# A DLRM kernel on one core: the first half of the tower ahead of the last block's transpose

## The chip, the core and the metric

The kernel runs on one core of one Trainium2 chip. The metric is the device time of one execution in microseconds (us), the median of several runs; less is better. All instructions of each engine stand in program order: the kernel is written engine by engine, with semaphores between them, and no scheduler reorders anything.

## What is computed

For 1024 samples, 32 embedding rows of 32 numbers each are gathered, one from each of 32 tables. A compressed interaction network of two layers runs over them, then a tower of three dense layers. Cut to what matters:

```python
e = jnp.stack([tbl_0[ids[:, 0]], ..., tbl_31[ids[:, 31]]], axis=1)    # 1024 x 32 fields x 32 dims
x0 = prev = e
for W in (filter_0, filter_1):                                       # 1024 x 128, then 4096 x 128
    z = jnp.einsum('bhd,bmd->bhmd', x0, prev).reshape(b, h * m, d)
    prev = relu(jnp.einsum('bpd,pn->bnd', z, W))
    outs.append(prev)
z = jnp.sum(jnp.concatenate(outs, axis=1), axis=-1)                  # 1024 x 256
h = jnp.concatenate([z, dense_ctx], axis=1)                          # 1024 x 272
h = jnp.maximum(h @ W_top1 + b_top1, 0.0)                            # 512 wide
h = jnp.maximum(h @ W_top2 + b_top2, 0.0)                            # 256 wide
y = h @ W_top3                                                       # 1024 x 1
```

All of it is in fp32; the products of the second layer are made of three matmuls of high and low parts.

## The kernel before

The batch is cut into 8 blocks of 128 samples. A slot g is one block at one of the 32 dims, so there are 256 slots (`SLOTS`), and four slots make a tile t. For each slot TensorE (PE) multiplies the relu of the first layer (`p_hi`, `p_lo`) by the second filter, 8 banks of 512 columns, each with three matmuls (`product`, L505 to L507). The result of a bank must still be scaled by the embedding of its fields and summed over the fields. Four of the eight banks go to ScalarE (ACT), which scales them (`scale_bank`, L305) so that GpSimd (POOL) can add them up (`fold_products`, L216 to L224); the other four go to VectorE (DVE), which scales and adds in one step (`multiply_add`, L427, 16 steps a slot), then merges two chains (L433) and adds the relu to the block's sum over the dims (`sum2`, L446).

PE makes the four ACT banks two slots ahead (`A_LEAD`), in a ring of three PSUM banks from `A_AT` = 2 (`for_act`); the DVE banks go through a ring of three from `D_AT` = 5 (`for_dve`), each waiting until DVE has read the bank that it overwrites (semaphore `mac`). Bank 0 is for the first layer and for transposes, bank 1 for the ends of DVE's chains. In the last two slots, 254 and 255, no ACT banks are left to make.

When a block's 32 slots are done, `turn_sum2` (L527) transposes the block's sums on PE, and ACT copies them to `sums` (`take_sum2`, L312); POOL folds the first layer's sums into the other half of `sums` (`fold_sum1`, L230 and L233).

At the end stands the tower. The batch is taken in two halves of 512 samples, four blocks each. For each half the first layer has four groups o of 128 outputs, each of three matmuls into one PSUM bank: the dense context (L572, fp32r), then the two halves of `sums` (L573, L574, fp32, two instructions of 512 columns each). ACT takes each with bias and Relu into `hidden` (L350). The second layer is two outputs by four matmuls for each half (L579), with Relu into `hidden2` (L355), the third two matmuls for each half into one row (L585), copied to `y` (L359). Semaphore `t_mm` counts PE's groups, `t_act` ACT's. Before, PE's order is: last products, transpose of the last block, all eight first groups, both second layers, both third layers. The first group waits for the transpose's copy, since one wait covers all blocks.

Of the kernel before, what the change touches and what calls it, by code (L numbers as in the profile page):

```python
# [10 lines left out]
ACT = mybir.ActivationFunctionType  # L11

P = 128
# [5 lines left out]
BLOCKS = BATCH // P  # L19
D_TILE = 4  # L20
COLS = D_TILE * P
T_BLOCK = DIM // D_TILE
TILES = BLOCKS * T_BLOCK
SLOTS = TILES * D_TILE
# [4 lines left out]
A_BANKS = 4  # L29
D_BANKS = BANKS - A_BANKS  # L30
A_LEAD = 2
# [12 lines left out]
L1_BANK, T_BANK = 0, 1  # L44
A_RING, A_AT = 3, 2
D_RING, D_AT = 3, 5


def build_dlrm(nc, ctx_t, ids, tables, w_top1, b_top1, w_top2, b_top2, w_top3, filt0, filt0_t, filt1, ident, out):
    es = ExitStack()  # L50
    with es:
# [28 lines left out]
        sums = sb("sums", [P, 2, BATCH], F32)  # L80
        bias1 = sb("bias1", [P, TOP1 // P], F32)
        bias2 = sb("bias2", [P, TOP2 // P], F32)
        w3 = sb("w3", [P, TOP2 // P], F32)
        t1_w = sb("t1_w", [P, 2, TOP1], F32)
        t2_w = sb("t2_w", [P, 4, TOP2], F32)
        ctx_in = sb("ctx_in", [96, 2, COLS], F32)
        wc_in = sb("wc_in", [96, TOP1], F32)
        ctx_hhl = sb("ctx_hhl", [96, 2, COLS], F32R)
        wc_lhh = sb("wc_lhh", [96, TOP1], F32R)
        y = sb("y", [1, BATCH], F32)  # L90
# [3 lines left out]
        hidden = [x_flat[:, 2048 * n:2048 * (n + 1)] for n in range(2)]  # L94
# [14 lines left out]
        small_in = sem("small_in")  # L109
# [146 lines left out]
        def _(act):  # L256
# [53 lines left out]
            def take_sum2(k):  # L310
                act.wait_ge(s2_turned, k + 1)
                nc.scalar.activation(sums[:, 1, k * P:(k + 1) * P], s2_ps, ACT.Copy).then_inc(s2_taken, 1)  # L312
# [13 lines left out]
            for g in range(SLOTS):  # L326
# [14 lines left out]
                        half_high(t + 2)  # L341
                if dd == 3 and t % T_BLOCK == T_BLOCK - 4 and t + 4 < TILES:
                    order_by_dim(block_of(t + 4))
            take_sum2(BLOCKS - 1)

            act.wait_ge(small_in, 16 * 5)
            for half in range(2):
                for o in range(4):
                    act.wait_ge(t_mm, 4 * half + o + 1)
                    nc.scalar.activation(hidden[half][:, o * COLS:(o + 1) * COLS], ps[:, 4 * half + o, :],  # L350
                                         ACT.Relu, bias=bias1[:, o:o + 1]).then_inc(t_act, 1)
            for half in range(2):
                for o in range(2):
                    act.wait_ge(t_mm, 8 + 2 * half + o + 1)
                    nc.scalar.activation(hidden2[half][:, o, :], ps[:, 2 * half + o, :],  # L355
                                         ACT.Relu, bias=bias2[:, o:o + 1]).then_inc(t_act, 1)
            for half in range(2):
                act.wait_ge(t_mm, 12 + half + 1)
                nc.scalar.activation(y[0:1, half * COLS:(half + 1) * COLS], ps[0:1, 4 + half, :],  # L359
                                     ACT.Copy).then_inc(t_act, 1)  # L360

        @block.vector
# [114 lines left out]
        @block.tensor  # L477
        def _(pe):
            def turn_x(t):

                k, d = block_of(t), D_TILE * (t % T_BLOCK)
                if t % T_BLOCK == 0:
                    pe.wait_ge(emb_by_dim, k + 1)
                if t >= 1:
                    pe.wait_ge(x_taken, t)
                if t >= 3:
                    pe.wait_ge(sum1_done, t - 1)
                nc.tensor.transpose(xt_ps, emb_df[:, k % 2, d:d + D_TILE, :].rearrange("p d f -> p (d f)"),  # L488
                                    eye[:]).then_inc(x_turned, 1)

            def l1_full(t, n):
                if n == 0:
                    pe.wait_ge(w0_ready, 1)
                    pe.wait_ge(z1_ready, Z1_OPS * (t + 1))
                nc.tensor.matmul(ps[:, L1_BANK, :], w0_in[:, 0, n, :], z1[:, n, :], start=(n == 0), stop=False)  # L495

            def l1_half(t):
                pe.wait_ge(half_lo, t + 1)
                nc.tensor.matmul(ps[:, L1_BANK, :], w0_lhh[:], half_hl[:], start=False, stop=True).then_inc(l1_done, 1)  # L499

            def product(g, c, bank):

                t, cols = g // D_TILE, slice((g % D_TILE) * P, (g % D_TILE + 1) * P)
                to = ps[:, bank, :]
                nc.tensor.matmul(to, p_hi[:, t % 2, cols], w1_lo[:, c, :], start=True, stop=False)  # L505
                nc.tensor.matmul(to, p_hi[:, t % 2, cols], w1_hi[:, c, :], start=False, stop=False)  # L506
                return nc.tensor.matmul(to, p_lo[:, t % 2, cols], w1_hi[:, c, :], start=False, stop=True)  # L507

            def for_act(g, c):
                n = A_BANKS * g + c  # L510
                if g % D_TILE == 0 and c == 0:
                    pe.wait_ge(p_lo_ready, g // D_TILE + 1)
                if n >= A_RING:
                    pe.wait_ge(a_taken, n - A_RING + 1)
                product(g, c, A_AT + n % A_RING).then_inc(ya_ready, 1)

            def for_dve(g, c):
                n = D_BANKS * g + c
                if n >= D_RING:
                    pe.wait_ge(mac, H_BANK * (n - D_RING + 1))  # L520
                product(g, A_BANKS + c, D_AT + n % D_RING).then_inc(yd_ready, 1)

            def turn_sum2(k):
                pe.wait_ge(summed, BLOCK_SLOTS * (k + 1))
                pe.wait_ge(x_taken, min(T_BLOCK * (k + 1) + 4, TILES))
                pe.wait_ge(sum1_done, min(T_BLOCK * (k + 1) + 2, TILES))
                nc.tensor.transpose(s2_ps, sum2_rows[:, k % 2, :], eye[:]).then_inc(s2_turned, 1)  # L527

            pe.wait_ge(eye_in, 16)
            for t in range(3):  # L530
                turn_x(t)
            for n in range(SHIFTS):
                l1_full(0, n)
            pe.wait_ge(w0_lo_ready, 1)
            l1_half(0)
            pe.wait_ge(w1_lo_ready, 1)
            for g in range(A_LEAD):
                for c in range(A_BANKS):
                    for_act(g, c)
            l1_full(1, 0)  # L540
            l1_full(1, 1)
            for g in range(SLOTS):
                t, dd = g // D_TILE, g % D_TILE
                for c in range(A_BANKS):
                    if g + A_LEAD < SLOTS:
                        for_act(g + A_LEAD, c)
                    for_dve(g, c)

                    if dd == 0 and t + 1 < TILES:
                        if c < 2:  # L550
                            l1_full(t + 1, 2 + c)
                        elif c == 2:
                            l1_half(t + 1)
                    if dd == 1 and c == 2:
                        if t + 3 < TILES:
                            turn_x(t + 3)
                        if t % T_BLOCK == 0 and t:
                            turn_sum2(block_of(t) - 1)
                    if dd == 3 and c >= 2 and t + 2 < TILES:
                        l1_full(t + 2, c - 2)  # L560
            turn_sum2(BLOCKS - 1)

            pe.wait_ge(small_in, 16 * 5)
            pe.wait_ge(ctx_lo, 2)
            pe.wait_ge(sum1_folded, 2 * BLOCKS)
            pe.wait_ge(s2_taken, BLOCKS)
            for half in range(2):
                c = slice(half * COLS, (half + 1) * COLS)
                for o in range(4):
                    n = slice(o * P, (o + 1) * P)  # L570
                    to = ps[:, 4 * half + o, :]
                    nc.tensor.matmul(to, wc_lhh[:, n], ctx_hhl[:, half, :], start=True, stop=False)  # L572
                    nc.tensor.matmul(to, t1_w[:, 0, n], sums[:, 0, c], start=False, stop=False)  # L573
                    nc.tensor.matmul(to, t1_w[:, 1, n], sums[:, 1, c], start=False, stop=True).then_inc(t_mm, 1)  # L574
            for half in range(2):
                pe.wait_ge(t_act, 4 * (half + 1))
                for o in range(2):
                    for k in range(4):
                        last = nc.tensor.matmul(ps[:, 2 * half + o, :], t2_w[:, k, o * P:(o + 1) * P],  # L579
                                                hidden[half][:, k * COLS:(k + 1) * COLS], start=(k == 0), stop=(k == 3))  # L580
                    last.then_inc(t_mm, 1)
            for half in range(2):
                pe.wait_ge(t_act, 8 + 2 * (half + 1))
                for k in range(2):
                    last = nc.tensor.matmul(ps[0:1, 4 + half, :], w3[:, k:k + 1], hidden2[half][:, k, :],  # L585
                                            start=(k == 0), stop=(k == 1))
                last.then_inc(t_mm, 1)


# [37 lines left out]
```

## Time and profile before

| | |
|---|---|
| median of 3 runs | 1876.88 us (1875.71 to 1877.93) |
| the profiled execution | 1877.48 us, span 1875.7 us |
| TensorE's mean granted clock | 0.995 of 2.4 GHz |
| PE busy | 1736.5 us (93%) |
| DVE busy | 1535.6 us (82%) |
| ACT busy | 1285.4 us (69%) |
| POOL busy | 1399.2 us (75%) |

The span is the time from the first to the last instruction; the execution's own time is 1.8 us longer. A granted clock of 1.00 is the 2.4 GHz level, 0.50 the 1.2 GHz level. PEld is TensorE's loading of weights, which lies beside its matmuls. Matmuls are pipelined: the record of one is longer than the step from its start to the next one's.

### The profile page before, as it was taken

What the parts mean: (1) busy time and instruction counts of PE and PEld (TensorE: products, weight loads), DVE (VectorE), ACT (ScalarE), POOL (GpSimd) and SP (SyncE); (2) the same over time, 40 slices, a digit from 0 to 9 for tenths busy, and PEclk for the clock granted to TensorE, in tenths of its full rate; (3) what the DMA queues carried; (4) which work ended last, traced back from release to release, by engine and by line L of the source; (5) the groups of instructions that cost most, each with busy time, mean ns of one, the idle gap of its engine ahead of it and who ended that gap; (6) DMA issues with size and microseconds to landing.
All of it is one profiled execution on the core that took longest, in us unless ns stands there. A gap on an engine that the chain in (4) does not pass through costs nothing.

```text
span 1875.7 us, 27920 instructions
## 1 busy us (share of the span) xinstructions
PE 1736.5 (93%) x6872; PEld 1268.9 (68%) x6872; DVE 1535.6 (82%) x5127; ACT 1285.4 (69%) x4387; POOL 1399.2 (75%) x1044
## 2 busy tenths in 40 slices
PE   0389999999999999999999999999999999999998
PEld 0167777777777777777777777777777777777773
DVE  1169888888988898898888888888988898888881
ACT  1167777777777777677777777777777777777772
POOL 7079978777887887787788778877877876666670
PEclk9989999999999999999999999999999999999999
DMA  3222122122212221221221122222221211111100
GB/s 103 72 70 63 59 70 65 58 65 70 57 61 68 67 61 60 70 60 61 66 71 54 61 70 67 59 62 71 60 60 66 70 55 58 68 60 59 60 1 0
DMA packets 85190, 115.19 MB, mean 61 GB/s; under 512 B 16065, under 2 KB 37185, under 8 KB 84898
## 3 DMA queue, kind: packets, MB, share of 16 engines
q1 hardware_dynamic: 76834, 109.20, 16.7%
q0 software_dynamic: 8192, 4.21, 2.9%
q8 instruction: 54, 0.88, 0.2%
q14 instruction: 110, 0.90, 0.1%
HBM read 104.96 MB, written 8.39 MB: 60 GB/s over the span
## 4 chain that ended last, share of the span: by engine, by line
PE 81%; DVE 10%; issue 3%; POOL 2%; DMA 1%; SPq 1%; ACT 0%; DVEq 0%; POOLq 0%
PE ps L505 23%; PE ps L507 22%; PE ps L506 21%; PE ps L495 12%; DVE acc L427 7%; POOL emb L209 2%; DVE sum_wide L411 2%; PE ps L488 1%; PE ps L499 1%; DMA x_rep<-x_by_field 1%; PE ps L579 1%; DVE sum_rows L446 1%; SPq L196 1%; DMA x_by_field<-x_t 0%; SPq L186 0%
## 5 line engine op out<-in xcount | busy, mean ns | idle before, releaser
L305 ACT ACTIVATE scaled<-ps,emb 128x128 f32<-128x128 f32 x4096 | 1144.2, 373 | 289.3 <-PE ps L507 285.5
L427 DVE SCALAR_TENSOR_TENSOR acc<-ps,emb,acc 128x128 f32<-128x128 f32 x3328 | 954.9, 345 | 173.1 <-PE ps L507 170.5
L505 PE MATMUL ps<-w_lo,p_hi 128*128 128x512 f32 x2048 | 923.2, 451 | 10.5 <-ACT scaled L305 7.1
L216 POOL TENSOR_TENSOR scaled<-scaled 128x1024 f32<-128x1024 f32 x256 | 614.6, 2401 | 343.5 <-ACT scaled L305 342.4
L507 PE MATMUL ps<-w_hi,p_lo 128*128 128x512 f32 x2048 | 802.2, 392 | 0.0
L506 PE MATMUL ps<-w_hi,p_hi 128*128 128x512 f32 x2048 | 801.7, 391 | 0.0
L505 PEld LDWEIGHTS ps<-w_lo,p_hi 128*128 128x128 f32 x2048 | 386.8, 189 | 195.0 <-issue 62.5
L506 PEld LDWEIGHTS ps<-w_hi,p_hi 128*128 128x128 f32 x2048 | 385.6, 188 | 123.5 <-issue 60.5
L507 PEld LDWEIGHTS ps<-w_hi,p_lo 128*128 128x128 f32 x2048 | 384.6, 188 | 84.6
L219 POOL TENSOR_TENSOR scaled<-scaled 128x512 f32<-128x512 f32 x256 | 331.4, 1295 | 20.1
L209 POOL DMA_INDIRECT emb<-table,ids_sb x256 | 254.3, 993 | 48.7 <-issue 19.2
L495 PE MATMUL ps<-z,w_in 128*128 128x512 f32 x512 | 265.6, 602 | 26.1 <-DVE z L389 26.1
L389 DVE TENSOR_TENSOR z<-ps,x_rep 128x512 f32<-128x512 f32 (+1 forms) x320 | 217.7, 682 | 60.3 <-ACT ps L285 60.3
L224 POOL TENSOR_TENSOR fold<-scaled 128x256 f32<-128x256 f32 x256 | 189.5, 740 | 20.1
L427 DVE SCALAR_TENSOR_TENSOR acc<-ps,emb,fold 128x128 f32<-128x128 f32 x512 | 155.3, 345 | 43.8 <-PE ps L507 39.8
L291 ACT ACTIVATE half_hl<-z 96x512 fp32r<-96x512 f32 x64 | 40.5, 633 | 151.2 <-DVE z L389 151.2
L495 PEld LDWEIGHTS ps<-z,w_in 128*128 128x128 f32 x512 | 98.3, 192 | 51.6 <-issue 30.5
L488 PE MATMUL ps<-eye,emb_df 128*128 128x128 f32 x64 | 19.7, 308 | 93.9 <-ACT emb_df L269 50.5
L427 DVE SCALAR_TENSOR_TENSOR ps<-ps,emb,acc 128x128 f32<-128x128 f32 x256 | 89.6, 350 | 0.0
L488 PEld LDWEIGHTS ps<-eye,emb_df 128*128 128x128 f32 x64 | 9.0, 141 | 118.4 <-issue 117.1
L433 DVE TENSOR_TENSOR ps<-ps,acc 128x128 f32<-128x128 f32 x256 | 74.0, 289 | 0.0
L446 DVE SCALAR_TENSOR_TENSOR sum_rows<-ps,sum_rows 128x128 f32<-128x128 f32 x248 | 70.0, 282 | 0.0
(45 smaller groups left out, 391.3 us busy)
## 6 DMA issues: line engine op xcount, KB each, us to landing
x_rep<-x_by_field SPq DMA_DIRECT2D x320, 256.0 KB
x_rep<-x_by_field SPq DMA_DIRECT2D x64, 192.0 KB
x_by_field<-x_t SPq DMA_DIRECT2D x512, 16.0 KB
emb<-table,ids_sb POOLq DMA_INDIRECT x256, 4.9
scaled<-filt SPq DMA_DIRECT2D x1, 2048.0 KB, 10.0
t_w<-w_top SPq DMA_DIRECT2D x2, 512.0 KB, 10.2
w_in<-filt SPq DMA_DIRECT2D x1, 320.0 KB, 3.3
w_in<-filt_t SPq DMA_DIRECT2D x1, 320.0 KB, 3.6
```

The source lines that it names most:

```text
L209: nc.gpsimd.indirect_dma_start(emb[:, k % 3, f, :], None, tables[f], bass.IndirectOffsetOnAxis(ids_sb[:, k, f:f + 1].bitcast(U32), 0)).the ...
L216: nc.gpsimd.tensor_tensor(scaled[:, s, 0:8, :], scaled[:, s, 0:8, :], scaled[:, s, 8:16, :], ALU.add).then_inc(halved, 1)
L219: nc.gpsimd.tensor_tensor(scaled[:, s, 0:4, :], scaled[:, s, 0:4, :], scaled[:, s, 4:8, :], ALU.add).then_inc(halved, 1)
L224: nc.gpsimd.tensor_tensor(fold[:, s, :, :], scaled[:, s, 0:2, :], scaled[:, s, 2:4, :], ALU.add).then_inc(folded, 1)
L305: one = nc.scalar.activation(scaled[:, g % 3, H_BANK * c + j, :], ps[:, A_AT + n % A_RING, j * N2:(j + 1) * N2], ACT.Copy, scale=field_sca ...
L389: nc.vector.tensor_tensor(z1[rows, n, :], ps[rows, L1_BANK, :], x_rep[rows, t % 2, 1 + n, :], ALU.mult).then_inc(z1_ready, 1)
L427: nc.vector.scalar_tensor_tensor(to, ps[:, D_AT + n % D_RING, j * N2:(j + 1) * N2], field_scalar(g, H_BANK * (A_BANKS + c) + j), before, A ...
L446: nc.vector.scalar_tensor_tensor(rows, chains_end(g), 0.0, rows, ALU.max, ALU.add).then_inc(summed, 1)
L495: nc.tensor.matmul(ps[:, L1_BANK, :], w0_in[:, 0, n, :], z1[:, n, :], start=(n == 0), stop=False)
L505: nc.tensor.matmul(to, p_hi[:, t % 2, cols], w1_lo[:, c, :], start=True, stop=False)
L506: nc.tensor.matmul(to, p_hi[:, t % 2, cols], w1_hi[:, c, :], start=False, stop=False)
L507: return nc.tensor.matmul(to, p_lo[:, t % 2, cols], w1_hi[:, c, :], start=False, stop=True)
```

## The change

The first layer of the tower becomes a function `t1(half, o)` on PE, and the groups of the first half, which need only blocks 0 to 3, are issued earlier: t1(0, 0) behind the products of slot 254, t1(0, 1) behind those of slot 255, t1(0, 2) and t1(0, 3) behind the loop, all ahead of the transpose of the last block's sums. They use the three banks of the ACT ring, which has no more products by then. Behind the transpose PE's order is t2(0), t1(1, 0) to t1(1, 3), t2(1), t3(0), t3(1); ACT's order follows it. The counts on `t_act` and `t_mm` change accordingly, and the second and third layers use other PSUM banks. The diff, in its core:

```diff
--- before.py
+++ after.py
@@ -44,6 +44,7 @@
 L1_BANK, T_BANK = 0, 1
 A_RING, A_AT = 3, 2
 D_RING, D_AT = 3, 5
+Y_BANKS = (D_AT + 2, A_AT)
 
 
 def build_dlrm(nc, ctx_t, ids, tables, w_top1, b_top1, w_top2, b_top2, w_top3, filt0, filt0_t, filt1, ident, out):
@@ -341,22 +342,29 @@
                         half_high(t + 2)
                 if dd == 3 and t % T_BLOCK == T_BLOCK - 4 and t + 4 < TILES:
                     order_by_dim(block_of(t + 4))
+
+            def relu_t1(half, o):
+                act.wait_ge(t_mm, 6 * half + o + 1)
+                nc.scalar.activation(hidden[half][:, o * COLS:(o + 1) * COLS], ps[:, A_AT + o % A_RING, :],
+                                     ACT.Relu, bias=bias1[:, o:o + 1]).then_inc(t_act, 1)
+
+            def relu_t2(half):
+                for o in range(2):
+                    act.wait_ge(t_mm, 6 * half + 4 + o + 1)
+                    nc.scalar.activation(hidden2[half][:, o, :], ps[:, D_AT + o, :],
+                                         ACT.Relu, bias=bias2[:, o:o + 1]).then_inc(t_act, 1)
+
+            act.wait_ge(small_in, 16 * 5)
+            for o in range(4):
+                relu_t1(0, o)
             take_sum2(BLOCKS - 1)
-
-            act.wait_ge(small_in, 16 * 5)
-            for half in range(2):
-                for o in range(4):
-                    act.wait_ge(t_mm, 4 * half + o + 1)
-                    nc.scalar.activation(hidden[half][:, o * COLS:(o + 1) * COLS], ps[:, 4 * half + o, :],
-                                         ACT.Relu, bias=bias1[:, o:o + 1]).then_inc(t_act, 1)
-            for half in range(2):
-                for o in range(2):
-                    act.wait_ge(t_mm, 8 + 2 * half + o + 1)
-                    nc.scalar.activation(hidden2[half][:, o, :], ps[:, 2 * half + o, :],
-                                         ACT.Relu, bias=bias2[:, o:o + 1]).then_inc(t_act, 1)
+            relu_t2(0)
+            for o in range(4):
+                relu_t1(1, o)
+            relu_t2(1)
             for half in range(2):
                 act.wait_ge(t_mm, 12 + half + 1)
-                nc.scalar.activation(y[0:1, half * COLS:(half + 1) * COLS], ps[0:1, 4 + half, :],
+                nc.scalar.activation(y[0:1, half * COLS:(half + 1) * COLS], ps[0:1, Y_BANKS[half], :],
                                      ACT.Copy).then_inc(t_act, 1)
 
         @block.vector
@@ -520,6 +528,23 @@
                     pe.wait_ge(mac, H_BANK * (n - D_RING + 1))
                 product(g, A_BANKS + c, D_AT + n % D_RING).then_inc(yd_ready, 1)
 
+            def t1(half, o):
+
+                c, n = slice(half * COLS, (half + 1) * COLS), slice(o * P, (o + 1) * P)
+                if o == 0:
+                    pe.wait_ge(sum1_folded, BLOCKS * (half + 1))
+                    pe.wait_ge(s2_taken, BLOCKS // 2 * (half + 1))
+                if half == 0 and o == 0:
+                    pe.wait_ge(small_in, 16 * 5)
+                    pe.wait_ge(ctx_lo, 2)
+                    pe.wait_ge(a_taken, A_BANKS * SLOTS)
+                elif o >= A_RING:
+                    pe.wait_ge(t_act, 6 * half + o - A_RING + 1)
+                to = ps[:, A_AT + o % A_RING, :]
+                nc.tensor.matmul(to, wc_lhh[:, n], ctx_hhl[:, half, :], start=True, stop=False)
+                nc.tensor.matmul(to, t1_w[:, 0, n], sums[:, 0, c], start=False, stop=False)
+                nc.tensor.matmul(to, t1_w[:, 1, n], sums[:, 1, c], start=False, stop=True).then_inc(t_mm, 1)
+
             def turn_sum2(k):
                 pe.wait_ge(summed, BLOCK_SLOTS * (k + 1))
                 pe.wait_ge(x_taken, min(T_BLOCK * (k + 1) + 4, TILES))
@@ -558,33 +583,35 @@
                             turn_sum2(block_of(t) - 1)
                     if dd == 3 and c >= 2 and t + 2 < TILES:
                         l1_full(t + 2, c - 2)
+                    if g >= SLOTS - A_LEAD and c == 3:
+                        t1(0, g - (SLOTS - A_LEAD))
+            t1(0, 2)
+            t1(0, 3)
             turn_sum2(BLOCKS - 1)
 
-            pe.wait_ge(small_in, 16 * 5)
-            pe.wait_ge(ctx_lo, 2)
-            pe.wait_ge(sum1_folded, 2 * BLOCKS)
-            pe.wait_ge(s2_taken, BLOCKS)
-            for half in range(2):
-                c = slice(half * COLS, (half + 1) * COLS)
-                for o in range(4):
-                    n = slice(o * P, (o + 1) * P)
-                    to = ps[:, 4 * half + o, :]
-                    nc.tensor.matmul(to, wc_lhh[:, n], ctx_hhl[:, half, :], start=True, stop=False)
-                    nc.tensor.matmul(to, t1_w[:, 0, n], sums[:, 0, c], start=False, stop=False)
-                    nc.tensor.matmul(to, t1_w[:, 1, n], sums[:, 1, c], start=False, stop=True).then_inc(t_mm, 1)
-            for half in range(2):
-                pe.wait_ge(t_act, 4 * (half + 1))
+            def t2(half):
+                pe.wait_ge(t_act, 4 if half == 0 else 10)
                 for o in range(2):
                     for k in range(4):
-                        last = nc.tensor.matmul(ps[:, 2 * half + o, :], t2_w[:, k, o * P:(o + 1) * P],
+                        last = nc.tensor.matmul(ps[:, D_AT + o, :], t2_w[:, k, o * P:(o + 1) * P],
                                                 hidden[half][:, k * COLS:(k + 1) * COLS], start=(k == 0), stop=(k == 3))
                     last.then_inc(t_mm, 1)
-            for half in range(2):
-                pe.wait_ge(t_act, 8 + 2 * (half + 1))
+
+            def t3(half):
+                if half:
+                    pe.wait_ge(t_act, 12)
                 for k in range(2):
-                    last = nc.tensor.matmul(ps[0:1, 4 + half, :], w3[:, k:k + 1], hidden2[half][:, k, :],
+                    last = nc.tensor.matmul(ps[0:1, Y_BANKS[half], :], w3[:, k:k + 1], hidden2[half][:, k, :],
                                             start=(k == 0), stop=(k == 1))
                 last.then_inc(t_mm, 1)
+
+            pe.wait_ge(merged, SLOTS)
+            t2(0)
+            for o in range(4):
+                t1(1, o)
+            t2(1)
+            t3(0)
+            t3(1)
 
 
 def kernel(**inputs):
```

What this does to the order of the instructions, at three places (names: `w_lo` and `w_hi` are the parts of the second filter, `wc_lhh` and `ctx_hhl` the context's weights and data, `t_w` the tower's weights, `x_rep` the buffer in which `hidden` lies, `z` that of `hidden2`, `scaled` ACT's scaled products).

PE before, from the last bank of slot 255 into the tower:

```order
L505 MATMUL ps<-w_lo,p_hi 128x512 [waits mac]
L506 MATMUL ps<-w_hi,p_hi 128x512
L507 MATMUL ps<-w_hi,p_lo 128x512
L527 MATMUL ps<-eye,sum_rows 128x128 [waits sum1_done,x_taken,summed]
L572 MATMUL ps<-ctx_hhl,wc_lhh 128x512 [waits sum1_folded,s2_taken,ctx_lo,small_in]
L573 MATMUL ps<-sums,t_w 128x512
L574 MATMUL ps<-sums,t_w 128x512
```

Here the transpose stands ahead of every tower group, and the first group asks for the copy behind it (`s2_taken`).

PE in the changed kernel, from the last bank of slot 254 to the first of slot 255:

```order
L513 MATMUL ps<-w_lo,p_hi 128x512 [waits mac]
L514 MATMUL ps<-w_hi,p_hi 128x512
L515 MATMUL ps<-w_hi,p_lo 128x512
L544 MATMUL ps<-ctx_hhl,wc_lhh 128x512 [waits ctx_lo,small_in,a_taken,s2_taken,sum1_folded]
L545 MATMUL ps<-sums,t_w 128x512
L546 MATMUL ps<-sums,t_w 128x512
L513 MATMUL ps<-w_lo,p_hi 128x512 [waits mac]
```

The first tower group now stands between the products of the last two slots, ahead of all of slot 255.

PE in the changed kernel, from the group t1(0, 3) past the transpose to t1(1, 0):

```order
L544 MATMUL ps<-ctx_hhl,wc_lhh 128x512 [waits t_act]
L545 MATMUL ps<-sums,t_w 128x512
L546 MATMUL ps<-sums,t_w 128x512
L552 MATMUL ps<-eye,sum_rows 128x128 [waits sum1_done,x_taken,summed]
L596 MATMUL ps<-x_rep,t_w 128x512 [waits t_act,merged]
L596 MATMUL ps<-x_rep,t_w 128x512 x7
L544 MATMUL ps<-ctx_hhl,wc_lhh 128x512 [waits s2_taken,sum1_folded]
L545 MATMUL ps<-sums,t_w 128x512
```

The transpose stands behind the four groups of the first half, and the wait for its copy (`s2_taken`) behind the first half's second layer.

ACT before, from its last scaling to the end:

```order
L305 ACTIVATE scaled<-ps,emb 128x128 x3
L312 ACTIVATE sums<-ps 128x128 [waits s2_turned]
L350 ACTIVATE x_rep<-ps,bias 128x512 [waits t_mm,small_in]
L350 ACTIVATE x_rep<-ps,bias 128x512 [waits t_mm] x7
L355 ACTIVATE z<-ps,bias 128x512 [waits t_mm] x4
L359 ACTIVATE y<-ps 1x512 [waits t_mm] x2
```

Here the copy comes first, and all eight Relus of the first layer stand in one row.

ACT in the changed kernel, the same stretch:

```order
L306 ACTIVATE scaled<-ps,emb 128x128 x3
L348 ACTIVATE x_rep<-ps,bias 128x512 [waits t_mm,small_in]
L348 ACTIVATE x_rep<-ps,bias 128x512 [waits t_mm] x3
L313 ACTIVATE sums<-ps 128x128 [waits s2_turned]
L354 ACTIVATE z<-ps,bias 128x512 [waits t_mm] x2
L348 ACTIVATE x_rep<-ps,bias 128x512 [waits t_mm] x4
L354 ACTIVATE z<-ps,bias 128x512 [waits t_mm] x2
L367 ACTIVATE y<-ps 1x512 [waits t_mm] x2
```

The copy of the last block's sums stands behind the four Relus of the first half, and the second layer's Relus between the two halves of the first.

## Rows read from the trace of the kernel before

**Rows 1.** Table of stretches: length, busy us of each engine (instructions), granted clock, DMA.

```profile
1700.00:1800.00 100.00, 98.60 (x395) 72.66 (x394) 87.91 (x298) 71.74 (x251) 65.10 (x46) 1.00 0.14 49
...
1826.20:1837.10 10.90, 7.00 (x24) 3.67 (x23) 10.79 (x42) 0.48 (x2) 5.56 (x5) 0.94 0.01 2
1837.10:1842.50 5.40, 4.91 (x8) 2.40 (x9) 0.00 (x0) 0.43 (x2) 0.00 (x0) 0.50 0.00 0
```

**Rows 2.** Chain that ended last, in order of time: start us, us, what.

```profile
1836.79 0.30 DVE sum_rows L446
...
1837.13 0.49 PE ps L527
...
1837.64 0.29 ACT sums L312
1837.93 0.14 issue
1838.07 0.77 PE ps L572
...
1842.25 0.43 PE ps L572
...
1844.41 0.24 PE ps L572
...
1856.14 13.73 PE ps L579 x32
1869.87 3.54 PE ps L585 x8
...
1873.43 0.59 ACT y L359
```

**Rows 3.** Timeline of PE: start us, us, instruction, [idle before, releaser].

```profile
1826.02 0.39 PE L505 MATMUL ps<-w_lo,p_hi 128*128 128x512 f32 x1
...
1826.70 0.39 PE L505 MATMUL ps<-w_lo,p_hi 128*128 128x512 f32 x1
...
1828.63 0.50 PE L505 MATMUL ps<-w_lo,p_hi 128*128 128x512 f32 x1 [0.26 <-DVE acc L427]
1828.97 0.40 PE L506 MATMUL ps<-w_hi,p_hi 128*128 128x512 f32 x1
1829.20 0.40 PE L507 MATMUL ps<-w_hi,p_lo 128*128 128x512 f32 x1
...
1833.16 0.50 PE L505 MATMUL ps<-w_lo,p_hi 128*128 128x512 f32 x1 [0.26 <-DVE acc L427]
...
1833.73 0.40 PE L507 MATMUL ps<-w_hi,p_lo 128*128 128x512 f32 x1
```

**Rows 4.** Timeline of ACT, POOL and DVE in the last 50 us.

```profile
1825.54 1.14 ACT L305 ACTIVATE scaled<-ps,emb 128x128 f32<-128x128 f32 x4 [0.22 <-PE ps L507]
...
1830.58 0.73 POOL L224 TENSOR_TENSOR fold<-scaled 128x256 f32<-128x256 f32 x1
...
1831.79 0.61 DVE L427 SCALAR_TENSOR_TENSOR acc<-ps,emb,fold 128x128 f32<-128x128 f32 x2
...
1856.18 0.69 ACT L350 ACTIVATE x_rep<-ps,bias 128x512 f32<-128x512 f32 x1 [1.27 <-PE ps L574]
```

**Rows 5.** Table of stretches in slices of 1 us, columns as in rows 1.

```profile
86.00:87.00 1.00, 0.00 (x0) 0.00 (x0) 0.73 (x2) 0.24 (x1) 0.00 (x0) 1.00 0.25 98
...
1829.00:1830.00 1.00, 0.73 (x4) 0.29 (x3) 1.00 (x6) 0.00 (x0) 0.92 (x2) 1.00 0.00 0
...
1835.00:1836.00 1.00, 0.00 (x0) 0.00 (x0) 1.00 (x5) 0.00 (x0) 0.00 (x0) 0.88 0.03 8
...
1842.00:1843.00 1.00, 1.00 (x4) 0.63 (x3) 0.00 (x0) 0.66 (x1) 0.00 (x0) 0.70 0.00 0
```

**Rows 6.** Timeline of PE near the start.

```profile
87.11 0.47 PE L505 MATMUL ps<-w_lo,p_hi 128*128 128x512 f32 x1 [1.50 <-DVE p_lo L399]
```

**Rows 7.** Waits of PE, 200 to 1820 us: us in total, times, longest.

```profile
PE ps L488 <- DVE sum_wide L411: 35.0, 50, 0.7
```

## The prediction, made before the changed kernel ran

> **What bounds the kernel now.** I read four views: the table of stretches for the shape of the end, the chain that ended last in order of time for its length, the timeline for single steps, and the same table in 1 us stretches for TensorE's clock. The first shows a body that the change does not touch: from 1700 to 1800 us TensorE (PE) is busy 98.60 of 100 us at the full clock, and VectorE (DVE) 87.91 [rows 1]. The order of DVE, POOL and SP is the same in both kernels, and PE's and ScalarE's (ACT's) as far as slot 254. So only the last 50 us can differ.
>
> There the chain [rows 2] tells a second story. No scaled product for ACT is left after slot 253, so DVE sets the pace: it is busy 10.79 of the 10.90 us from 1826.20 to 1837.10 and PE 7.00 [rows 1]. DVE's last sum ends at 1837.09, PE turns it, ACT copies it, and only at 1838.07 does the first tower group start. Meanwhile PE had no work from 1834.13 on (its last product, 1833.73 + 0.40 [rows 3]). In that idle time the granted clock fell from 2.4 to 1.2 GHz, at some time in the slice from 1835 to 1836, whose mean is 0.88, and it came back within 1842 to 1843, whose mean is 0.70 [rows 5]. The first tower group took 1842.25 - 1838.07 = 4.18 us and the second 1844.41 - 1842.25 = 2.16; the six behind took (1856.14 - 1844.41)/6 = 1.955 each [rows 2]. The low clock thus cost 4.18 + 2.16 - 2 x 1.955 = **2.43 us**. From 1838.07 to the end PE works without a gap: 8 groups, two second layers of 13.73/2 = 6.865, both third layers in 3.54, until 1873.41 [rows 2].
>
> **The change, part by part.** Times below are us after 1800, at the end of an instruction.
>
> 1. t1(0, 0), behind bank 3 of slot 254. That bank's last product ends at 29.20 + 0.40 = 29.60 [rows 3]. The group's own waits are over by then: the latest is ACT's last scaling, 1825.54 + 1.14 = 26.68 [rows 4], 2.9 us earlier; the two folds and the transposes that it asks for are those of the first four blocks, of which three more have passed since. One group costs 1.955, so it ends at 31.56. Queued behind it on PE is the first bank of slot 255. It now ends 0.68 later (three products in a row: 1826.02 to 1826.70 [rows 3]), at 32.24. DVE wanted it at 31.79 [rows 4]; with the 0.04 of a hand-over (PE's end at 1856.14 [rows 2] to ACT's start at 1856.18 [rows 4]) it starts at 32.28. **DVE is 0.49 us late**, and its last sum comes at 37.58 instead of 37.09. POOL's fold for that slot, ready at 1830.58 + 0.73 = 31.31 [rows 4], is not later than the products.
>
> 2. Slot 255. Banks 1 and 2 have DVE's release early enough. Bank 3 waited for DVE's fourth step on bank 0 and started at 33.16 [rows 3], 1.37 after DVE's start at 31.79; now 32.28 + 1.37 = 33.65, and it ends 0.97 later, as before (33.16 to 34.13 [rows 3]), at 34.62.
>
> 3. t1(0, 1) to t1(0, 3) follow without a gap: 34.62 + 3 x 1.955 = **40.49**. The wait of the last one is for the first Relu, which ends near 32.3. All four stand at the full clock, since PE has work throughout. The transpose of the last sums, ready at 37.58, now waits for PE and not for DVE.
>
> 4. The hand-over to t2(0), which asks for the Relu of t1(0, 3). Hand-over 0.04, Relu 0.69 [rows 4], and 0.14 from ACT's end to PE's start, as before t1 today [rows 2]. Then the first matmul is not pipelined: a product lasts 0.40 where the step is 0.23 [rows 3], 0.17 more, and behind a wait the step is 1828.97 - 1828.63 = 0.34 [rows 3], 0.11 more. Together **1.15 us**. The transpose lies inside this gap, and its copy stands on ACT behind the Relu, off the path, since t1(1, 0) asks for it 7 us later. So t2(0) ends at 40.49 + 1.15 + 6.87 = 48.51.
>
> 5. t1(1, 0) to t1(1, 3): 4 x 1.955 = 7.82, to 56.33. The banks that they overwrite were read long before.
>
> 6. t2(1) asks for the Relu of t1(1, 3). Before, t2(0) stood in that place and hid it; now nothing does: 1.15 again. It ends at 56.33 + 1.15 + 6.87 = 64.35. Then both third layers: t3(0) has no wait left, t3(1) asks for a Relu that t3(0) hides (0.04 + 0.69 + 0.14 against half of 3.54). They end at 64.35 + 3.54 = **67.89**, where they ended at 73.41. The copy and the store behind are the same.
>
> The sum is 73.41 - 67.89 = **5.5 us**. As a check from the other side: from 29.60 on PE has 4 x 0.68 + 8 x 1.955 + 13.73 + 3.54 = 35.6 us of full-speed work; it took 43.8 before, with 8.2 of idling and low clock, and now takes 38.3, with 2.7. The profiled execution took 1877.48 us with a span of 1875.7, so it would take 1872.0; it was 0.6 above the median of the runs, 1876.88, and from that the forecast is **1871.3 us**.
>
> What no row shows is a first matmul of the second layer behind a Relu. Its gap lies between 0.69 (the Relu alone) and 1.32: the 0.34 by which the first tower matmul, 0.77 behind its wait at the low clock, passes its step of 0.43 [rows 2], in place of 0.28, and a second 0.11. I take 1.15, which is nearest to the row at the full clock. Two of them move the sum from 5.2 to 6.4. Nor does a row show fp32 groups between two products of a DVE-bound slot: below, DVE would not be late at all and 0.49 would come back; above, t1(0, 0) would run at the low clock and cost 1.96 more. I take the sum of single steps, as steps of both kinds stand at their own length one behind the other in the rows.
>
> **A rule against it.** In the slice from 1829 to 1830 PE is busy 0.73 with short waits, and the clock stays at 1.00 [rows 5]; 50 waits of up to 0.7 us for DVE in the body, 35.0 us together [rows 7], leave the body at 1.00 [rows 1]. The Trainium skill, "TensorE: Matmul & The Clock Gate", section "A second HAM failure mode: psum-queue depth-cycling", says that frequent short idling of PE between groups of matmuls is enough to make its clock swing between its levels. By that rule the two new gaps would each bring the low clock back; the rows in hand speak against it, so it has only a rival's chance.
>
> **The rivals.**
> - *The clock falls in a new gap.* Each fall costs 2.43 us again: one gives 1873.8, two give 1876.2. For: gaps of some 1.15 us are longer than the 0.7 of the body. Against: near the start PE idled for 1.50 us until 87.11 [rows 6], and the slice inside, with no matmul at all, stands at 1.00 [rows 5]; at the end the slice from 1835 to 1836 with its 0.88 puts the fall some 1.6 us behind the last product at 1834.13. Both are longer than a gap here. Chance 0.07.
> - *Slower: the clock falls in the first gap and does not come back.* From there 6.87 + 7.82 + 6.87 + 3.54 = 25.1 us of PE work remain and would take twice that: 1896. It decides from 11 us at the low level on, which lose the 5.5 that were won. Against: in the same place PE's steady work brought it back between 4 and 5 us after 1838.07 [rows 2, 5]. Chance 0.02.
> - *The tower is not moved in time.* Should one of the five waits in front of t1(0, 0) end late, slot 255 stands behind it, DVE starves, and the gain is eaten: no change, 1876.9, if it ended some 5.5 us behind 29.60. ACT's last scaling, the one wait that belongs to these slots, is over 2.9 us before [rows 4]. Chance 0.03.
>
> **How the numbers follow.** The forecast keeps 0.88. A measurement of this kernel tells 0.2%, 3.75 us, from no change, so faster means below 1873.1: the forecast's 1871.3 lies 1.8 below that, and the runs before spread by 1.1 on both sides, which takes 0.02 from it. Faster 0.86; same 0.12 (one or two falls of the clock, the late wait, and that 0.02); slower 0.02. The range takes in a gain of 6.9 (both gaps at their least, DVE not late) and the spread, 1876.9 - 6.9 - 1.1 = 1868.9, and above the single fall of the clock with some of the spread, 1874.3. The second fall, the slower case and the late wait lie outside, with less than 0.1 between them.
>
> **What would show it.** Right: DVE's last sum about 0.5 us later; four tower groups of 1.955 us with no slice at the low clock after 1826; the transpose near 40.5 and not behind DVE; PE's two longest gaps of about 1 us in front of t2(0) and t2(1); the end of the third layer 5.5 us earlier. Wrong: a stretch at 0.50 behind a gap (first rival), a wait of PE on ACT's scaling in slot 254 (third), DVE more than 1 us late, or a body that moved, where no instruction did.

## The result and the profile after

The changed kernel takes 1871.47 us (median of 8 runs, 1870.70 to 1872.04), the kernel before 1877.45 us in the same 8 rounds (1875.61 to 1878.07). The ratio is 0.997, with a 95% interval from 0.9959 to 0.9981: faster by 0.19 to 0.41%. The forecast was 1871.3 us.

I measure the end of the kernel as the prediction does: from the end of the last product of slot 254 to the end of the third layer, called the **tail** from here on. Before it took 1873.41 - 1829.60 = 43.81 us [rows 2, 3]. First the table of stretches of the changed kernel (columns as in rows 1):

```profile
1700.00:1800.00 100.00, 98.60 (x395) 72.63 (x394) 87.69 (x298) 71.91 (x251) 65.15 (x46) 1.00 0.14 49
1826.20:1837.50 11.30, 11.01 (x37) 6.33 (x35) 10.14 (x40) 1.38 (x2) 5.34 (x5) 1.00 0.01 2
1837.50:1842.00 4.50, 3.74 (x11) 1.61 (x10) 0.00 (x0) 1.54 (x3) 0.00 (x0) 1.00 0.00 0
```

The body's row is that of before to the digit for PE. In the 11 us in which DVE finished and PE was busy 7.00 us [rows 1], PE is now busy 11.01 of 11.30, at a clock of 1.00; the stretch at 0.50 is gone. The chain that ended last, in order of time (start us, us, what):

```profile
1828.61 0.23 PE ps L515
1828.84 0.23 PE ps L544
...
1830.79 0.24 PE ps L513
...
1832.91 0.50 PE ps L513
...
1833.87 0.23 PE ps L544
...
1839.75 0.02 issue
1839.77 0.70 ACT x_rep L348
1840.47 0.14 issue
1840.60 7.10 PE ps L596 x16
1847.71 0.23 PE ps L544
...
1855.54 0.02 issue
1855.56 0.70 ACT x_rep L348
1856.26 0.04 issue
1856.30 7.13 PE ps L596 x16
1863.43 3.54 PE ps L604 x8
```

The reader is to see that DVE, which was busy for 10.79 of the 10.90 us before the transpose [rows 1] and led the chain there [rows 2], is out of it from bank 3 of slot 254 on. In its place stand the products of slot 255 and four tower groups, and behind them twice an ACT piece between two PE pieces: the hand-overs in front of the two second layers. The chain ends at 1863.43 + 3.54 = 1866.97, so the tail is 1866.97 - 1828.84 = **38.13 us**, 5.68 less than before. The spans differ by 6.5; the other 0.8 lies ahead of slot 254, whose last product ends 0.76 earlier, and is no gain of the change (last section).

The timeline of the same kernel shows DVE's delay, its last sum, the transpose and PE's idle time in front of the second layers (in brackets):

```profile
1831.54 0.61 DVE L435 SCALAR_TENSOR_TENSOR acc<-ps,emb,fold 128x128 f32<-128x128 f32 x2 [0.41 <-PE ps L515]
1836.54 0.29 DVE L454 SCALAR_TENSOR_TENSOR sum_rows<-ps,sum_rows 128x128 f32<-128x128 f32 x1
1839.57 0.27 PE L552 MATMUL ps<-eye,sum_rows 128*128 128x128 f32 x1
1840.60 1.95 PE L596 MATMUL ps<-x_rep,t_w 128*128 128x512 f32 x4 [0.76 <-ACT x_rep L348]
1856.30 1.98 PE L596 MATMUL ps<-x_rep,t_w 128*128 128x512 f32 x4 [0.78 <-ACT x_rep L348]
```

### The profile page after: what moved, and what is told of

Its sections match the earlier page's. It is cut to its first block, busy times and chain, and to the rows that moved or that the text cites. A ratio compares the mean times of both kernels' runs of the same rounds, so it can differ in the third digit from the quotient of the medians.

```text
span 1869.2 us, 27922 instructions
## 1 busy us (share of the span) xinstructions
PE 1732.1 (93%) x6872; PEld 1267.2 (68%) x6872; DVE 1535.1 (82%) x5127; ACT 1288.1 (69%) x4387; POOL 1402.8 (75%) x1044
## 4 chain that ended last, share of the span: by engine, by line
PE 82%; DVE 10%; issue 3%; POOL 2%; DMA 1%; SPq 1%; ACT 0%; DVEq 0%; POOLq 0%
PE ps L513 23%; PE ps L515 22%; PE ps L514 22%; PE ps L503 12%; DVE acc L435 6%; POOL emb L210 2%; DVE sum_wide L419 2%; PE ps L496 1%; PE ps L507 1%; PE ps L596 1%; DMA x_rep<-x_by_field 1%; SPq L197 1%; DVE sum_rows L454 1%; DMA x_by_field<-x_t 0%; SPq L187 0%
```

## The experiments

All of them are read by their tails; the time of each run is set against the kernel before in the same rounds. The end of the last product of slot 254 is its start plus its length. Each tail is of one execution, the profiled one; the times are medians.

| kernel | last product of slot 254 ends | third layer ends | tail | tail expected | time, us | ratio to before (95%) |
|---|---|---|---|---|---|---|
| before | 1829.60 | 1873.41 | 43.81 | | 1877.45 | |
| changed | 1828.84 | 1866.97 | 38.13 | 38.29 | 1871.47 | 0.997 (0.9959 to 0.9981) |
| four groups behind the loop | 1830.28 | 1869.86 | 39.58 | 39.6 | 1873.56 | 0.9979 (0.997 to 0.9989) |
| before, PE kept busy | 1830.69 | 1872.14 | 41.45 | 41.2 | 1875.49 | 0.9989 (0.998 to 0.9998) |
| no gaps | 1829.42 | 1865.52 | 36.10 | 36.3 | 1870.11 | 0.9965 (0.9952 to 0.9979) |
| one gap | 1829.03 | 1866.39 | 37.36 | 37.3 | 1870.67 | 0.9966 (0.9954 to 0.9978) |
| two groups ahead of slot 255 | 1830.22 | 1868.35 | 38.13 | 38.1 | 1872.26 | 0.9972 (0.9961 to 0.9983) |
| three groups ahead of it | 1830.31 | 1868.73 | 38.42 | 38.4 | 1872.46 | 0.9973 (0.9963 to 0.9983) |
| four groups ahead of it | 1829.32 | 1869.69 | 40.37 | 40.3 | 1875.98 | 0.9995 (0.9986 to 1.0004) |
| four ahead of it, PE kept busy | 1830.54 | 1870.91 | 40.37 | 40.4 | 1874.64 | 0.9985 (0.9976 to 0.9994) |
| no gaps, first group spread | 1830.03 | 1865.62 | 35.59 | 35.65 | 1869.80 | 0.9962 (0.9948 to 0.9975) |

**Four groups behind the loop.** What do the places in the slots bring?

```diff
-                    if g >= SLOTS - A_LEAD and c == 3:
-                        t1(0, g - (SLOTS - A_LEAD))
-            t1(0, 2)
-            t1(0, 3)
+            for o in range(4):
+                t1(0, o)
             turn_sum2(BLOCKS - 1)
```

> All four groups of the first half stand behind the loop, ahead of the transpose; none between the products. I count the tail from the end of the last product of slot 254 to the end of the third layer: 43.8 us before, 38.1 in the changed kernel. My theory (idle time filled, the low clock avoided, two hand-over gaps paid): DVE is no longer late, slot 255 ends 4.53 us after slot 254 as before, then 4 x 1.955, a gap of 1.09, 6.87, 7.83, a gap of 1.03, 6.87 and 3.54: a tail of 39.6 us, 4.2 us faster than before, 1.45 slower than the changed kernel, no slice at the low clock. Rival A (the place in the slots is what the change lives on, since behind the loop PE waits for DVE as it did): no faster than before. Rival B (DVE's lateness costs on the path): as fast as the changed kernel or faster.

Its chain at the first of the four groups, at the hand-over behind the last and at the third layer:

```profile
1834.80 0.24 PE ps L544
...
1842.62 0.02 issue
1842.64 0.70 ACT x_rep L348
...
1866.32 3.54 PE ps L602 x8
```

The tail is 39.58 us, 4.23 shorter than before and 1.45 longer than in the changed kernel, and from 1826 to 1848 no slice of 1 us is under 1.00. So three quarters of the gain come without any group between products, and both rivals fall. The places in the slots give the rest: PE waits for DVE's release in slot 255 anyway, and of the first group's 1.955 us there 1.45 are free.

**Before, PE kept busy.** What did the low clock cost? Two fp32 and five fp32r matmuls into a bank that nobody reads stand ahead of the transpose.

```diff
+            pe.wait_ge(a_taken, A_BANKS * SLOTS)
+            idle = ps[:, A_AT, :]
+            nc.tensor.matmul(idle, t1_w[:, 0, 0:P], sums[:, 0, 0:COLS], start=True, stop=False)
+            nc.tensor.matmul(idle, t1_w[:, 1, 0:P], sums[:, 1, 0:COLS], start=False, stop=False)
+            for n in range(5):
+                nc.tensor.matmul(idle, wc_lhh[:, 0:P], ctx_hhl[:, 0, :], start=False, stop=n == 4)
             turn_sum2(BLOCKS - 1)
```

> The kernel before with 2.9 us of matmuls that nobody reads put on PE between the last product and the transpose, so that PE does not idle there; the order of everything else is as before. My theory: the clock stays at 1.00, the first two tower groups take 1.955 us each, and the tail falls by 2.4 us for them and 0.2 for the transpose: 2.6 us faster than before. Rival A (the clock is all that the change won): 5.7 us faster. Rival B (the long first groups have another cause than the clock, such as first reads of weights or of sums): no faster than before.

A slice inside the first group of this run (the same slice of before has a clock of 0.50), and its chain at the first two groups and at the second layer:

```profile
1840.00:1841.00 1.00, 1.00 (x4) 0.38 (x2) 0.00 (x0) 0.00 (x0) 0.00 (x0) 1.00 0.00 0
```

```profile
1838.87 0.14 issue
1839.00 0.47 PE ps L578
...
1841.19 0.23 PE ps L578
...
1843.14 0.24 PE ps L578
...
1854.86 13.73 PE ps L585 x32
1868.60 3.54 PE ps L591 x8
```

The eight groups take 1854.86 - 1839.00 = 15.86 us against 18.07 before [rows 2], and the transpose with its hand-over 0.15 less: the tail falls by 2.36 us. So the low clock was the cause of the long first groups (rival B falls), it is less than half of the 5.68 (rival A falls), and its price is 2.36 and not 2.6: at the full clock the first group, which stands behind a wait, takes 1841.19 - 1839.00 = 2.19 us, and I had counted 1.955 for it.

**No gaps, and one gap.** Both put all eight first groups ahead of both second layers, with a ring of three banks through all eight; the one-gap version leaves the transpose where the change has it, the other moves it.

```diff
-            t2(0)
             for o in range(4):
                 t1(1, o)
+            t2(0)
             t2(1)
```

and in the version without gaps also, with ACT's copy ahead of the Relu of t1(0, 3):

```diff
             t1(0, 2)
-            t1(0, 3)
             turn_sum2(BLOCKS - 1)
+            t1(0, 3)
```

> The changed kernel with the transpose between t1(0, 2) and t1(0, 3), its copy on ACT ahead of the Relu of t1(0, 3), and all eight first groups ahead of both second layers. My theory: no wait of PE for ACT is left behind the loop, so both gaps (1.09 and 1.03 us) go and the transpose (0.25) comes onto PE's path: tail 36.3 us, 7.5 us faster than before, 1.9 faster than the changed kernel. Rival (the gaps are not idle time in fact, or PE only waits elsewhere): as the changed kernel, within 0.5 us.

> The changed kernel with all eight first groups ahead of both second layers, the transpose left behind t1(0, 3). So only the second gap should go. My theory: the first gap grows from 1.09 to 1.26 us, since t1(1, 0) now asks for the copy that stands behind the Relu on ACT; the second, 1.03, goes: tail 37.3 us, 6.5 us faster than before, 0.9 faster than the changed kernel. Rival (the transpose behind DVE is what ends the first gap, not the Relu): the first gap is the same or shorter than 1.09.

The chain of the version without gaps, past the transpose to the end:

```profile
1838.36 0.11 PE ps L554
1838.47 0.23 PE ps L546
...
1848.24 13.73 PE ps L598 x32
1861.98 3.54 PE ps L605 x8
```

and of the version with one gap, at that gap:

```profile
1839.93 0.02 issue
1839.96 0.69 ACT x_rep L349
1840.64 0.18 ACT sums L314
1840.82 0.25 issue
1841.07 0.47 PE ps L545
```

Without gaps no ACT piece is left in the chain before the last copy, and the tail falls by 2.03 us more, to 36.10. With one gap it falls by 0.77, where 0.86 was expected. There the copy behind the Relu ends the gap, and the first matmul behind it ends at 1841.07 + 0.47 = 1841.54, 1.61 behind 1839.93; less its own 0.24 the gap is 1.37, which is 0.11 more than I had for it. The gaps of the changed kernel are thus real idle time, and an order in which other PE work stands behind each group wins it back. Both medians lie under the changed kernel's, but they come from other rounds, and the intervals of the three ratios overlap: the times don't decide among them, the tails do.

**Two, three and four groups ahead of slot 255.** From which point does DVE's lateness count? The diff is that for four; with two and three the others stay behind the loop.

```diff
-                    if g >= SLOTS - A_LEAD and c == 3:
-                        t1(0, g - (SLOTS - A_LEAD))
-            t1(0, 2)
-            t1(0, 3)
+                    if g == SLOTS - 2 and c == 3:
+                        for o in range(4):
+                            t1(0, o)
```

> The changed kernel with t1(0, 1) also ahead of slot 255, so that two groups stand between the products of slots 254 and 255 and DVE is made later by one group more. My theory (DVE's lateness is off the path as long as its last sum comes before PE has done the four groups): DVE's start on slot 255 is 0.5 + 1.95 = 2.5 us later than before, and the end of t1(0, 3) and the tail are the changed kernel's, 38.1 us within 0.2. Rival (DVE still ends the path, and the changed kernel lost 0.5 us to it): 1.95 us slower than the changed kernel, a tail of 40.1.

> Three groups ahead of slot 255, the fourth behind the loop. My theory has its turning point here: DVE starts 0.5 + 2 x 1.95 = 4.4 us later than before, its last sum comes 11.9 us behind the last product of slot 254, about 1 us behind PE's end of t1(0, 3) and about when its Relu is over; the transpose (0.3) then stands between: a tail of 38.4 us, 0.3 longer than the changed kernel's, and an idle time of PE of 1 us in which the clock stays: 5.4 us faster than before. Rival (DVE ends the path by its full lateness from two groups on): a tail of 40.

> The changed kernel with all four groups of the first half ahead of slot 255. My theory: now DVE counts. Its start on slot 255 is 0.5 + 3 x 1.95 = 6.4 us later than before, its last sum comes 3 us behind the point at which PE is through with its work, the transpose waits for it, and t2(0) behind the transpose starts 2.2 us later than in the changed kernel: a tail of 40.3 us, 3.5 us faster than before. The Relu in front of t2(0) is then hidden. Rival (PE's order alone decides, and it has the same work): the tail of the changed kernel, 38.1.

DVE's start on slot 255 with two groups ahead of it, and its wait for PE (timeline):

```profile
1834.86 0.61 DVE L435 SCALAR_TENSOR_TENSOR acc<-ps,emb,fold 128x128 f32<-128x128 f32 x2 [2.35 <-PE ps L515]
```

The transpose with three groups ahead of it, in the timeline of that run:

```profile
1842.26 0.33 PE L552 MATMUL ps<-eye,sum_rows 128*128 128x128 f32 x1 [1.05 <-DVE sum_rows L454]
```

And with four groups, the transpose and a slice of PE's wait for it (timeline, and table in slices of 1 us):

```profile
1843.22 0.33 PE L552 MATMUL ps<-eye,sum_rows 128*128 128x128 f32 x1 [3.00 <-DVE sum_rows L454]
```

```profile
1842.00:1843.00 1.00, 0.00 (x0) 0.00 (x0) 0.93 (x4) 0.00 (x0) 0.00 (x0) 1.00 0.00 0
```

With two groups DVE starts 4.64 us behind the last product of slot 254 and not 2.19 [rows 3, 4], 2.45 later than before, and the tail is 38.13 us, the changed kernel's own. With three PE waits for DVE for the first time at the transpose, and the tail is 0.29 longer; with four it waits 3.00 us, and the tail is 40.37. The turning point lies where the sums put it. The times agree for two and three, but not for four: its median is 1.3 us under that of before, 1877.30, where 3.5 was expected, and its interval allows 2.6 at most. The profiled execution, with the tail as forecast, was the fastest of the 11, at 1873.74 us and a mean clock of 0.998. The three executions with a mean clock of 0.995 took 1877.11, 1878.24 and 1878.86.

**Four ahead of slot 255, PE kept busy.** The edit is the idle time's filling from above, put ahead of the transpose in the version with four groups.

> All four groups ahead of slot 255, and 2.9 us of matmuls that nobody reads between the last product and the transpose, where PE idled for 3.00 us. Open is why that order had the tail that I forecast (40.37 us) in its profile, but 1.3 us of gain in its times instead of 3.5. My theory: the clock falls in the idle time in most of its executions, not in the profiled one; with the idle time filled it does not: 3.5 us faster than before, the tail 40.4, and no execution with a mean clock under 0.997. Rival (DVE's lateness by 6.4 us, or the dense run of four groups, costs something in most executions that is no matter of the clock): the same 1.3 us.

The tail is 40.37 us again, and all 11 executions lie between 1873.10 and 1874.96, none under a mean clock of 0.997. The spread of 5.1 us shrank to 1.9, and the gain is 2.7 us, with 3.5 inside its interval. Nine of the 11 executions with the idle time open were slower than the slowest with it filled, while before took the same in both (1877.30 and 1877.33). So the missing time hangs on PE's idle time, and the rival falls, since DVE's lateness and the dense run of four groups are still there. That the cause is a fall of the clock in that idle time is argued, not shown: the three executions at 0.995 have the mean clock of the profile of before, whose clock fell in the tail, but no trace of this kernel shows such a fall, and the slow executions at 1876.58 and 1877.07 had a mean clock of 0.997, which fast ones had too.

**No gaps, first group spread.** The three matmuls of t1(0, 0) stand behind bank 2 and bank 3 of slot 254 and bank 0 of slot 255; `first` hands them out one by one.

```diff
-                    if g >= SLOTS - A_LEAD and c == 3:
-                        t1(0, g - (SLOTS - A_LEAD))
+                    if (g, c) in ((SLOTS - 2, 2), (SLOTS - 2, 3), (SLOTS - 1, 0)):
+                        next(first)
+            t1(0, 1)
             t1(0, 2)
```

> The version without gaps (transpose between t1(0, 2) and t1(0, 3), all first groups ahead of both second layers), and the three matmuls of t1(0, 0) one by one behind bank 2 and bank 3 of slot 254 and bank 0 of slot 255, the first one in time that PE spent waiting for DVE. My theory: DVE is on time with slot 255, bank 3 of that slot ends 4.5 us behind the last product of slot 254 and not 5.0, and the tail falls from 36.1 to 35.65 us: 7.9 us faster than before, which the time can't tell from the version without gaps, but the trace can. Rival (a change between fp32 and fp32r matmuls costs PE something each time): the tail is 36.1 or longer, with steps longer than 0.24 and 0.43 us at the changes.

Its timeline at DVE's start on slot 255, and its chain around the third matmul:

```profile
1832.25 0.59 DVE L437 SCALAR_TENSOR_TENSOR acc<-ps,emb,fold 128x128 f32<-128x128 f32 x2
```

```profile
1831.35 0.23 PE ps L517
1831.59 0.86 PE ps L548 x2
1832.44 0.23 PE ps L515
```

DVE starts 1832.25 - 1830.03 = 2.22 us behind the last product of slot 254, as before (2.19), without idling, and the tail is 35.59. The steps stay at 0.23 for a product and 0.43 for an fp32 matmul where the two kinds meet, so the rival falls. This is the shortest tail of all, 8.22 us under that of before; in time, 1869.80, it can't be told from the version without gaps.

## Why the prediction was right

By its own steps, each counted from the end of the last product of slot 254 (29.60 in the prediction, 28.84 in the profile):

1. *t1(0, 0) costs 1.955, DVE is 0.49 late.* The first product of slot 255 follows at 1830.79, 1.95 behind. DVE starts at 2.70 (forecast 2.68), 0.51 later than before, and its last sum ends 0.50 later: 1836.83 - 1828.84 = 7.99 against 1837.09 - 1829.60 = 7.49 [rows 2, 3]. That the late last sum costs nothing was argued in the prediction; two groups ahead of slot 255, with 2.45 us of lateness and the same tail, show it.
2. *Bank 3 of slot 255 ends at 5.02.* It ends at 1833.87, 5.03. Its first product starts at 1832.91, 1.37 behind DVE's start, as before, so here DVE's late start does stand on PE's path, as the prediction had it. The version with the spread group shows the price: there DVE is on time, bank 3 ends at 4.54, and the tail is 0.51 shorter than without gaps.
3. *t1(0, 3) ends at 10.89, at the full clock.* It ends at 1839.75, 10.91, and no slice is under 1.00. The run with PE kept busy shows that the low clock hung on the idle time; its price was sized too high, 2.43 against 2.36 with the transpose's share and 2.21 in the groups alone. The sum of the tail did not use that price, since it was made from full-speed steps.
4. *The gap in front of t2(0) is 1.15.* From 1839.75 to t2(0)'s end at 1847.71 it is 7.96; less 6.87 that is 1.09.
5. *t1(1, 0) to t1(1, 3) take 7.82.* They take 7.83.
6. *The gap in front of t2(1) is 1.15, and nothing hides it.* 1863.43 - 1855.54 - 6.87 = 1.02. The term was 0.13 too large: from ACT's end to PE's start it took 0.04 where the row of before, at t1's first group, had 0.14.

The sum was 5.5 us, the tail gave 5.68, and the ratio gives 3.6 to 7.7. The 0.16 between forecast and tail is mostly those two gaps. The version without gaps shows that the change pays for them: 2.03 us of the possible gain.

That the time came within 0.2 us of 1871.3 is partly luck. The forecast started from 1876.88 for the kernel before, which took 1877.45 in the rounds of the result; the two medians differ by 5.98 us, where the tail shows 5.68 and the sum gave 5.5. And the prediction took it that only the last 50 us can differ, and named a body that moved as a sign of being wrong. Slot 254 did end 0.76 earlier in the one profile than in the other; the row of the body is the same, though, and the shift comes at least in part from the start (last section).

Of the rivals, the fall of the clock in a new gap did not come: PE idled 0.76 and 0.78 us there, and the slices stand at 1.00.

```profile
1840.00:1841.00 1.00, 0.40 (x1) 0.30 (x2) 0.00 (x0) 0.63 (x2) 0.00 (x0) 1.00 0.00 0
1856.00:1857.00 1.00, 0.70 (x2) 0.46 (x3) 0.00 (x0) 0.25 (x1) 0.00 (x0) 1.00 0.00 0
```

Nor did it come in the profile with three groups, behind 1.05 us. So the rule of the Trainium skill, "TensorE: Matmul & The Clock Gate", section "A second HAM failure mode: psum-queue depth-cycling", by which short idling between groups makes the clock swing, was not seen at work in this kernel's short gaps. What the prediction held against that rival, that the clock falls some 1.6 us behind the last product, was too firm as a figure: with four groups it did not fall in 3.00 us in the profiled execution, and the last section has a fall behind 4.8 us of idling. But no fall that a profile shows came behind less than some 1.6 us, and the new gaps are shorter. The late wait did not come either: PE did not idle ahead of t1(0, 0).

## What to carry to other kernels

Where one engine finishes alone and another stands idle, count what the idle one does next and ask which part of it needs nothing of what is still to come; here half of the tower needed only blocks that were long done. When such work is moved, look for the waits that lose their cover: an order that runs one half to its end puts each producer directly ahead of its consumer, and a second independent half in between costs nothing and hid both hand-overs. A late end of the former bottleneck is free up to a point that can be worked out and tested, by moving one, two, three and four pieces; what others wait for before its end (here bank 3) still counts.

## What the runs showed of the hardware

Two things were new to me. One hand-over from PE through a 0.69 us Relu on ACT back to PE costs 1.02 to 1.09 us of PE's time, of which 0.76 to 0.78 appear as idling in the profile; the rest is the longer first matmul (the second layers take 7.10 and 7.13 us behind their waits and 13.73/2 = 6.87 without one), and in front of t2(0) the transpose. And when TensorE's clock falls in an idle time, and when it comes back, differs from one execution to the next, which is where part of this kernel's spread seems to come from. Near the start, in the same wait of 7.07 to 8.66 us for ACT, it fell in all eleven profiles, but PE had idled for 1.6 us by then in that of before (its last product ended at 93.33, and the slice from 94 to 95 has a mean of 0.98) and for 4.8 us in that with four groups ahead of slot 255 (92.55, and 0.69 from 97 to 98). The stretch from 95 to 100 us has a mean clock of 0.50 in the profile of before and 0.72 in that of the changed kernel. And the point at which slot 254 is done lies between 1828.84 and 1830.69 in the eleven profiles, though, but for one matmul of the spread group, no instruction ahead of it differs.

```profile
95.00:100.00 5.00, 0.00 (x0) 0.00 (x0) 3.72 (x6) 1.86 (x6) 3.72 (x4) 0.50 0.16 29
```

```profile
95.00:100.00 5.00, 0.00 (x0) 0.00 (x0) 3.62 (x6) 1.80 (x5) 3.08 (x4) 0.72 0.20 28
```

The first row is of the kernel before, the second of the changed one. The slices in which the clock came back, in the same order:

```profile
105.00:106.00 1.00, 1.00 (x5) 0.63 (x4) 0.00 (x0) 0.00 (x0) 0.92 (x2) 0.89 0.25 98
```

```profile
104.00:105.00 1.00, 1.00 (x4) 0.43 (x3) 0.00 (x0) 0.00 (x0) 1.00 (x1) 0.96 0.25 98
```

By their means it came back at 105.22 and at 104.08; PE's wait had ended at 100.39 and at 100.50. PE thus worked 4.83 and 3.58 us at half speed. As an estimate from these figures, the changed kernel lost 0.6 us less and started 0.1 later, which makes 0.5 of the 0.76 us by which its slot 254 ended earlier. That this is the cause of the spread is argued from these rows and was not tried.
